# Shift and scale weights of the first norm in four column pieces, and the first query units chunk by chunk

### Which function is being tuned?

```python
mod = (silu(c) @ wmod).reshape(B, 6, 1, 512)
sa, ca, ga, sb, cb, gb = ...                       # six vectors of 512 per sequence
h = layernorm(x) * (1 + ca) + sa                   # first norm, shift sa, scale 1 + ca
q_sel = (elu(h @ Wq.T + bq) + 1)[:, :, ::4, :]
den = einsum('bshd,hd->bsh', q_sel, z)[..., None] + 1e-6
x = x + ga * ((einsum('bshd,hde->bshe', q_sel, M) / den), repeated 4 times) @ Wo.T
h = layernorm(x) * (1 + cb) + sb
x = x + gb * (h @ base_W.T + base_b + routed LoRA of h)     # ga, gb clamped away from 0
```

### What does the change do?

The weights of the first norm's shift and scale come in four loads of 512 KB (128 columns of both), and each gives the shift and scale of one chunk: four products of 256 columns, a copy to SBUF by VectorE (which adds the 1 of the scale), two transposes into the other half of the bank, a reduction. The pieces alternate between two PSUM banks. Units 0 and 1 go chunk by chunk, both units in high and low, with the pieces between. Weights of units 0 and 1 come in two parts of 256 KB of k-chunks each. Unit 2 has the bank `ps_den` to itself, so the units after it alternate the other way. The load of `c` moves from the sync queue to ScalarE's, silu and the two forms of the query bias from VectorE to GpSimd. The second query load goes ahead of `mod2`, the statistics' last step of the second sequence's rows ahead of the splits of units 6 and 7, and the gate steps come one unit later.

```diff
-MOD_STEPS = {2: 2, 8: 3, 10: 4, 15: 5}
+MOD_STEPS = {3: 2, 8: 3, 10: 4, 15: 5}
-ITEMS = ["mod0", "mod1", "wq0", "mod2", "wq1", "mod3", ...
+ITEMS = ["mod0", "mod1", "wq0", "wq1", "mod2", "mod3", ...
+        def q_bank(u):
+            return ps_den if u == 2 else ps_main[u if u < 2 else (u - 1) % 2]
+        def piece_bank(j):
+            return [ps_mod, ps_den][j % 2]
...
-            sp.dma_start(cin[:, :, :], c_d).then_inc(c_in, 16)
             for t in range(TPB):
                 sp.dma_start(x_sb[:, t, :], x_d[t]).then_inc(x_in[t], 16)
-            load("mod0")
-            sp.dma_start(ring[:, slot("wq0"), 0:2 * KC * D], wq_d[0][:, 0:2 * KC * D]).then_inc(wq_first, 16)
-            load("mod1")
+            load_piece(0)
+            load_part(0)
+            load_piece(1)
+            load_part(1)
+            load_piece(2)
+            load_piece(3)
+            load("wq0")
             for t in range(TPB, TILES):
                 sp.dma_start(x_sb[:, t, :], x_d[t]).then_inc(x_in[t], 16)
-            load("wq0")
+            load("wq1")
             sp.dma_start(zin[:, :], z_d).then_inc(z_in, 16)
             load("mod2")
-            load("wq1")
...
# GpSimd
+            pool.tensor_scalar(ce[:, 1, :, :], ce[:, 0, :, :], 1.0, 1.0, ALU.add, ALU.mult).then_inc(ec_den, 1)
+            pool.tensor_tensor(ce[:, 2, :, :], ce[:, 1, :, :], minus[:, :, :], ALU.pow).then_inc(ec_den, 1)
...
-            for h in range(HEADS):
+            for i in range(2):
+                for h in range(2):
+                    part(i, h)
+            for h in range(2, HEADS):
                 wq_hi(h)
                 wq_lo(h)
-            rstd(2, 0, TPB, TILES)
+                if h == 5:
+                    rstd(2, 0, TPB, TILES)
...
# VectorE
+            def piece_evac(j):
+                dve.wait_ge(piece_done, j + 1)
+                dve.tensor_tensor(piece_row(j), piece_bank(j)[:, 0:2 * P], plus[:, :], ALU.add).then_inc(piece_row_ready, 1)
+            def piece_finish(j):
+                dve.wait_ge(pieceT_done, j + 1)
+                src = piece_bank(j)[:, 2 * P:4 * P].rearrange("p (c q r) -> p c r q", c=2, q=4)[:, :, 0:B, :]
+                dve.tensor_reduce(mods[:, j // 2, j % 2::2, :], src, AX.X, ALU.add).then_inc(piece_ready, 1)
...
-            mod_finish(0, 0)
+            piece_evac(0)
+            piece_finish(0)
+            piece_evac(1)
             ln1_full(0)
+            piece_finish(1)
             ln1_lo(0)
+            piece_evac(2)
+            piece_finish(2)
             ln1_lo(1)
-            mod_finish(1, 1)
+            piece_evac(3)
             ln1_full(2)
+            piece_finish(3)
             ln1_lo(2)
             ln1_lo(3)
...
# TensorE
-                    if u >= 2:
-                        pe.wait_ge(sig_ready, u - 1)
+                    if u == 2:
+                        pe.wait_ge(piece_ready, KC)
+                    elif u >= 3:
+                        pe.wait_ge(sig_ready, {3: 1, 4: 2}.get(u, u - 1))
...
             ln1_transpose(0)
             ln1_transpose(1)
-            mod_rows(0)
+            piece_rows(0)
             ln1_transpose(2)
+            piece_transpose(0)
             ln1_transpose(3)
-            mod_transpose(0)
-            query(0, 0, (0, 1))
-            mod_rows(1)
-            query(1, 0, (0, 1))
-            mod_transpose(1)
-            for u in range(2):
-                query(u, 1, (0, 1))
-            for half in range(2):
-                for u in range(2):
-                    query(u, half, (2, 3))
+            piece_rows(1)
+            for k in range(KC):
+                query(0, 0, (k,))
+                if k < KC - 1:
+                    piece_transpose(k + 1)
+                query(1, 0, (k,))
+                if k < KC - 2:
+                    piece_rows(k + 2)
+                query(0, 1, (k,))
+                query(1, 1, (k,))
```

### What does the profiler show before the change?

One profiled execution on the slowest core, in us unless ns is written; L12 is line 12 of the kernel. 1 busy time (PEld: TensorE's weight loads), 2 busy tenths in 40 slices (PEclk: granted clock), 3 DMA queues, 4 the chain that ended last, 5 costly groups with the idle time before them and its releaser, 6 DMA issues.

```text
span 176.9 us, 2415 instructions
## 1 busy us (share of the span) xinstructions
PE 163.6 (92%) x836; PEld 125.0 (71%) x836; DVE 116.5 (66%) x268; ACT 78.4 (44%) x163; POOL 77.3 (44%) x99
## 2 busy tenths in 40 slices
PE   6778989899999999999998989989999999999990
PEld 2344648687566785565686878778998989899980
DVE  5924773659663457666597599897564657657683
ACT  3016565329934456257101681634541515347410
POOL 2345879801011267408962275969240222202232
PEclk9999999999999999999999999999999999999999
DMA  4999999999999999000000920000101010100104
GB/s 114 370 374 409 420 415 417 424 270 211 217 271 220 231 250 217 14 0 0 0 7 4 378 100 0 0 0 0 65 0 59 0 59 0 58 7 0 59 0 178
DMA packets 7051, 25.74 MB, mean 146 GB/s; under 512 B 1528, under 2 KB 1784, under 8 KB 4864
## 3 DMA queue, kind: packets, MB, share of 16 engines
q1 hardware_dynamic: 6032, 19.31, 28.5%
q0 software_dynamic: 864, 6.29, 17.2%
q10 hardware_dynamic: 144, 0.00, 0.0%
HBM read 23.47 MB, written 2.13 MB: 145 GB/s over the span
## 4 chain that ended last, share of the span: by engine, by line
PE 60%; DVE 18%; DMA 11%; POOL 5%; issue 2%; SPq 1%; ACT 1%; DVEq 0%; ACTq 0%
PE bank L948 18%; PE bank L1021 14%; DMA ring<-wmod_dram 4%; DVE sig L702 4%; PE bank L1000 4%; PE bank L1039 4%; PE bank L1037 4%; DMA ring<-wq_dram 4%; PE bank L1038 4%; POOL WQ L332 3%; PE bank L892 3%; PE bank L1058 3%; DMA ring<-rscr 3%; DVE x_sb L791 2%; PE bank L963 2%
## 5 line engine op out<-in xcount | busy, mean ns | idle before, releaser
L948 PE MATMUL bank<-HT,WQ 128*128 128x512 f32 x192 | 48.7, 401 | 2.3 <-ACT HT L426 1.4
L948 PEld LDWEIGHTS bank<-HT,WQ 128*128 128x128 f32 x192 | 34.9, 188 | 15.2 <-issue 3.7
L1021 PE MATMUL bank<-MW_hi,ql 128*128 128x512 f32 x64 | 25.0, 391 | 0.0
L426 ACT ACTIVATE bank<-bank,mods 128x128 f32<-128x128 f32 (+1 forms) x38 | 16.3, 477 | 18.6 <-PE bank L933 18.6
L672 DVE SCALAR_TENSOR_TENSOR sig<-bank,bqs,et 128x512 f32<-128x512 f32 x16 | 12.0, 750 | 16.6 <-ACT et L470 16.6
L468 ACT ACTIVATE et<-bank,bqs 128x512 f32<-128x512 f32 x16 | 11.0, 687 | 25.2 <-PE bank L948 25.2
L1037 PE MATMUL bank<-WQ,HT 128*128 128x328 f32 x64 | 21.2, 331 | 1.0 <-ACT bank L514 1.0
L1039 PE MATMUL bank<-WQ,HT 128*128 128x328 f32 x64 | 20.0, 313 | 0.0
L306 POOL TENSOR_SCALAR rs<-mv 128x1 f32<-128x1 f32 (+2 forms) x11 | 2.3, 212 | 34.9 <-DVE mv L613 34.9
L386 POOL TENSOR_TENSOR x_sb<-et,x_sb 128x512 f32<-128x512 f32 x7 | 9.1, 1297 | 15.8 <-DVE et L836 15.7
L355 POOL DMA_DIRECT2D wosum<-wo_dram x6 | 5.8, 1034 | 22.7 <-DMA wosum<-wo_dram 22.7
(11 more groups left out here) (139 smaller groups left out, 329.3 us busy)
## 6 DMA issues: line engine op xcount, KB each, us to landing
ring<-wmod_dram SPq DMA_DIRECT2D x6, 1024.0 KB, 9.9
wosum<-wo_dram POOLq DMA_DIRECT2D x6, 1024.0 KB, 11.3
x_sb<-x_dram SPq DMA_DIRECT2D x8, 256.0 KB, 7.2
wosum<-wo_dram SPq DMA_DIRECT2D x2, 1024.0 KB, 11.0
ring<-rscr SPq DMA_DIRECT2D x2, 1024.0 KB, 5.7
out_dram<-x_sb SPq DMA_DIRECT2D x7, 256.0 KB, 2.0
ring<-fw_dram SPq DMA_DIRECT2D x2, 655.0 KB, 15.7
ring<-wq_dram SPq DMA_DIRECT2D x2, 512.0 KB, 9.7
```

What stands on the lines that cost most here:

```text
L426: return act.activation(dst, src, ACT.Identity, bias=shift, scale=scale)
L948: ins = pe.matmul(ps_main[u % 2][:, :], WQ[:, w, h, k, :], HT[:, b, half, k, :], start=(half == 0 and k == 0 and w == 0), stop=(half == 1 ...
L1021: ins = pe.matmul(ps_main[t % 2][:, :], lhs, MW[w][:, h, :], start=(h == 0 and a == 0 and w == 0), stop=(h == HEADS - 1 and a == 1))
```

### How long did it take before?

| what | before |
|---|---|
| median of 3 runs | 178.65 us (178.5 to 179.04) |
| the profiled execution's own time | 178.79 us, of which the span shown is 176.9 us |
| TensorE (PE) busy | 163.6 us, 92% of the span |
| VectorE (DVE), ScalarE (ACT), GpSimd (POOL) busy | 116.5, 78.4, 77.3 us |
| one split into the low part on VectorE (L625, 128x512) | 684 ns |
| granted TensorE clock, mean | 0.998 |

### What did the forecast say?

It took TensorE as the bound from 35.83 us on, with the start before it to be shortened: 2.0 + 0.86 + 0.46 = 3.3 us gained, nothing taken back, giving 175.3 us, in a range of 174.0 to 177.3 us.

### What happened to the run time?

Slower: a run takes 1.5% more time than it did.

| what | before | after |
|---|---|---|
| median | 178.84 us (178.5 to 179.1, 4 runs) | 181.47 us (180.2 to 181.71, 4 runs) |
| ratio to before, 95% interval | | 1.0149 (1.0108 to 1.019) |
| the profiled execution's own time, span | 178.79 us, 176.9 us | 181.57 us, 179.8 us |
| TensorE busy | 163.6 us | 166.6 us |
| granted TensorE clock, mean | 0.998 | 0.973 |

What follows compares the result with a forecast made beforehand.

Steps and rivals of the forecast that it cites:

- Whatever start-up time is saved before that should reach the end: From 35.83 us (unit 5) on, TensorE runs almost without a gap, so an earlier start was to shorten the time equally.
- The accumulating output-weight loads start earlier too, so the folds should still find them: At the folds of the output weights: loads were to be there in time; nothing was taken back from the gain.
- at about 12.1 us: 2.0 us gained: At the start: first query product at 12.1 instead of 14.09 us, half-size weight pieces landing about 2 us earlier.
- units 0 and 1 keep most: Behind the first query product: the same 24 products follow, so units 0 and 1 keep most of the 2.0 us.
- The wait of 0.86 us for the first sigmoid: At unit 2: having its own bank was to drop this wait, gaining 0.86 us.
- the transposes of the second sequence: The wait before them was to go, gaining 0.46 us, through the earlier second query load and second-sequence statistics.
- the sum: Start gains added: 2.0 for the first product, 0.86 for the sigmoid wait, 0.46 for the transposes wait: 3.3 us.
- It ends slower if four pieces make four serial round trips: Slow case at the start: four times 3.6 us, 25.6 instead of 22.3 us, time 180.6 us; slower had chance 0.05.

### Why was the prediction wrong?

The prediction was 175.3 us, from 174.0 to 177.3, with 0.88 for faster; measured were 181.47 us against 178.84 before.

**The main cause.** The start became faster, and TensorE then ran into work that came later than before: it stood still for 2.84 us until VectorE had finished the second gate step, which the change had moved from unit 5 to unit 6 while the products that need the gate's bank stayed behind unit 7. Late in that wait TensorE's granted clock fell from 1.00 to 0.50, the 1.2 GHz level, and the next products and one query unit took 6.83 us instead of 4.00. Gain 2.23 us, wait 2.84 us, clock 2.83 us: 3.44 us lost at this place, of which 2.6 us are left in the median. In the unchanged kernel, the gate steps moved one unit later by themselves made 183.02 us out of 178.5; in the changed kernel, twelve idle products put into the wait kept the clock at 1.00, brought the first fold forward from 71.59 to 68.42 us (0.4 us of it from a faster start in that execution), and the time down to 180.07 us. It is not the only cause: with the gate steps put back the kernel still took 181.67 us, now with a wait for the output weights at the first fold.

**"Whatever start-up time is saved before that should reach the end"**, for TensorE has almost no gap from unit 5 on. This is the step that failed. That TensorE did not wait there before showed in which order things came, and not with how much time to spare. The spare time was 1.2 us at the gate (done at 42.81 us, needed at 44.02) and 2.6 us at the first fold (the last load that it needs landed at 65.6 us, the fold started at 68.22). It was not asked for, and neither was what the change does to the other side of these two places. It made both later: the second gate step ended at 44.50 us, 1.7 us later, for a TensorE that came 2.2 us earlier, and the output weights, with the gate steps put back, landed at 68.58 us, 3.0 us later, for a TensorE that came 2.7 us earlier. The gate steps one unit later were late even for the old start (2.8 us of waiting in the unchanged kernel). Their move stands in the description of the change and was put at nothing.

**"The accumulating output-weight loads start earlier too, so the folds should still find them; I take nothing back for that."** Wrong as well, and this is the second cap. With the gate steps put back alone, TensorE reached the first fold at 65.50 us, waited 3.12 us for the output weights, and the clock fell again. These loads did start earlier (30.84 us instead of 32.39), but the first of them took 13.79 us instead of 10.86, and the transfers as a whole ran behind. Busy time from 0 to 40 us of the kernel before, clock, DMA share and GB/s last:

```profile
0.00:40.00 40.00, 33.67 (x153) 21.58 (x154) 23.42 (x58) 15.49 (x26) 21.95 (x33) 1.00 0.96 357
```

and of the changed kernel:

```profile
0.00:40.00 40.00, 36.21 (x179) 24.05 (x180) 26.55 (x61) 16.39 (x25) 25.15 (x44) 1.00 0.93 338
```

That is 14.3 MB against 13.5 MB (13.6 MB with the gate steps put back), and from 40 to 70 us both kernels' DMA engines are full (share 1.03) at 233 and 241 GB/s, so 0.8 MB less is some 3 us of transfer, an estimate from these rows. Two gaps are seen in the changed kernel's rows: a share of 0.79 from 20 to 25 us (before: 1.02) and 0.93 from 30 to 35 us at 342 GB/s (before: 1.01 at 419). With the ring order alone put back the second gap is gone (1.02 at 429 GB/s) and the first is not (0.76). By this, one reason is the ring: with the second query load ahead of the third modulation load, the fifth modulation load had to wait for GpSimd's last split and was issued at 31.4 us with the sixth, right beside the accumulating loads, instead of at 23.4 us. With the ring order alone put back the last load that the first fold needs landed at 66.3 us instead of 67.5, in one execution each. With gate steps and ring order both put back the kernel took 179.4 us, some 1.6 us less than with the gate steps alone by the ratios to before (1.0056 and 1.0148, intervals that just overlap), but not less than before. That the transfers take the rest was shown by leaving two of the six accumulating loads out: with the gate steps back that kernel took 176.69 us, 1.7 us below the unchanged kernel with the same loads left out (178.43 us). Why the transfers of the first 40 us run behind even in the old ring order stays open; smaller loads and later release of the ring's slots both fit, and neither was tried.

**The first query product "at about 12.1 us: 2.0 us gained", of which "units 0 and 1 keep most".** It came 1.05 us earlier, at 13.04 us; in the six profiled executions with the same code for this start it came at 12.62 to 13.62 us. The first piece of weights did land 2.0 us earlier (8.1 us instead of 10.1), but it was no longer what the product waited for. The chain there runs over GpSimd: c landed 3.07 us after its issue, the power took 1.68 us, and GpSimd's first part of the weights was ready last. The move of c and silu looked guilty, but with it undone (on top of the early gate steps) the first product came at 12.68 us instead of 12.62, and the time was the same. From the first product to the end of unit 1 the changed kernel took 8.93 us (to 21.97 us, which is the 24.72 us at which unit 2 ends less its 2.75 us) and the unchanged one 8.21 us (14.09 to 22.30 us), so only 0.33 us were left of the 2.0. The wait of 0.86 us for the first sigmoid went as predicted, and the transposes of the second sequence gained 0.94 us instead of 0.46 (1.75 us from the first to the last instead of 2.69). The start gained 2.23 us instead of 3.3. A third of the sum did not come, but this would not have changed the sign: with the gate steps put back and two output-weight loads left out, 1.6 us gained at unit 5 brought 1.7 us in the time (176.69 against 178.43 us).

**"It ends slower if four pieces make four serial round trips"**, at 3.6 us each. That price was far too high: the round trips cost 0.72 us between the first product and the end of unit 1 (8.93 against 8.21), which the earlier first product more than paid. The slow side came from another place.

The Trainium skill (TensorE: Matmul & The Clock Gate, Part 1: The HAM clock gate) says that the array's clock passes either all pulses of its source or half of them, depending on how busy TensorE has lately been. The rows agree: in the changed kernel the clock is 1.00 up to the wait, falls in it, and is 0.50 from 45 to 50 us behind it; with the gate steps back it is 0.53 from 70 to 75 us, behind the wait at the first fold.

### What carries over to other kernels?

Before counting a gain at the start, ask of every later join on the bottleneck engine how early its other side is ready: a wait of zero in the trace gives the order, not the slack. Ask as well whether the change moves that other side, for here both sides came later. When transfers are full for a long stretch, the bytes moved by a given time are the schedule: here a kernel that was 0.8 MB behind at 40 us had its output weights 1.9 us later at the first fold, and 3.0 us later with the gate steps put back. And a wait on TensorE can cost the clock behind it as well: here waits of 2.7 to 3.6 us cost another 1.6 to 3.1 us. Filling the wait with idle products shows that share by itself.

### What did the runs show that was not expected?

Six of the kernels had a wait of 2.7 to 3.6 us on TensorE in the middle, and each was followed by a stretch with the clock at half, which cost for example 1.6 us (unchanged kernel with late gate steps: 1.94 + 3.64 us for products that take 4.00 us), 2.8 us (the changed kernel) and 3.1 us (with the gate steps put back, at the first fold: folds, spread and denominators 6.32 us instead of 3.19). Two costs that could each be removed hid one another: with the gate wait gone, the fold wait appeared, and the time was 181.67 us instead of 181.47. The broadcast load of 1 MB of reciprocals, the same in all kernels, took 4.21 to 4.71 us in nine profiled executions and 6.31 us in the one with the idle products, and it lies on the chain; why is not shown.
